# Layer 2's last two attention batches and routing groups in a new order on all engines

**Profiler page.** How to read it: one execution, slowest core, us unless ns; L and a number is a source line. 1 busy time by engine, 2 the same in 40 slices (tenths; PEclk the granted TensorE clock), 3 DMA queues, 4 the chain that set the end, 5 groups by cost and what they waited for, 6 DMA issues and landing times.

```text
span 574.8 us, 13761 instructions
## 1 busy us (share of the span) xinstructions
PE 481.7 (84%) x3220; PEld 388.9 (68%) x3220; DVE 414.7 (72%) x2124; ACT 378.3 (66%) x1475; POOL 304.5 (53%) x368
## 2 busy tenths in 40 slices
PE   3767999999999979988899999999787239999930
PEld 1455777777777767667688988978666228878720
DVE  4889999999899996878887878887688504343403
ACT  1558888888888877655888898987674014453410
POOL 4486566756665832866344443435675612555650
PEclk9779999999999999989999999999899759999985
DMA  5461005721100000000021120000101121223107
GB/s 159 104 185 21 21 25 108 171 85 42 45 5 5 6 7 2 0 1 7 9 77 47 46 78 6 7 7 21 32 28 42 46 64 41 80 60 84 35 34 220
DMA packets 54552, 29.67 MB, mean 52 GB/s; under 512 B 19868, under 2 KB 51428, under 8 KB 54500
## 3 DMA queue, kind: packets, MB, share of 16 engines
q1 hardware_dynamic: 48052, 21.67, 15.0%
q0 software_dynamic: 2560, 4.90, 2.6%
q10 hardware_dynamic: 3888, 2.52, 1.5%
HBM read 16.07 MB, written 10.90 MB: 47 GB/s over the span
## 4 chain that ended last, share of the span: by engine, by line
PE 61%; issue 10%; DVE 8%; POOL 7%; DMA 6%; ACT 5%; SPq 1%; ACTq 0%; DVEq 0%; POOLq 0%
PE psS L900 11%; PE psA L956 9%; PE psS L1210 6%; PE psT L918 4%; PE psQ L871 4%; PE psO L936 4%; PE psQ L855 4%; PE psQ L1200 3%; PE psO L926 2%; DMA slot_rows<-Y,dest_u 2%; PE psO L927 2%; DVE sc L1611 2%; PE psO L1200 1%; PE psA L1200 1%; POOL wide_buf L645 1%
## 5 line engine op out<-in xcount | busy, mean ns | idle before, releaser
L1313 ACT ACTIVATE sc<-sc,negmax 128x97 f32<-128x97 f32 (+3 forms) x512 | 179.0, 354 | 26.9 <-DVE negmax L1611 26.2
L645 POOL TENSOR_TENSOR wide_buf<-bias,mask 128x132 f32<-128x132 f32 (+3 forms) x128 | 101.7, 811 | 88.0 <-DVE pn L1626 74.4
L1611 DVE CUSTOM_DVE_ANT_0 sc<-psS,wide_buf 128x97 f32<-128x97 f32 (+3 forms) x512 | 93.6, 238 | 25.2 <-PE psS L900 22.5
L900 PE MATMUL psS<-kk,qT 128*128 128x194 f32 (+3 forms) x512 | 102.6, 322 | 8.9 <-DVE negmax L1611 8.9
L900 PEld LDWEIGHTS psS<-kk,qT 128*128 128x128 f32 x512 | 80.1, 195 | 30.2 <-issue 26.6
L1313 ACT ACTIVATION_READ_ACCUMULATOR sc<-sc,negmax 128x1 f32 x512 | 97.5, 190 | 0.0
L592 POOL TENSOR_TENSOR qrn<-qssc,half 128x9 f32<-128x9 f32 (+1 forms) x32 | 55.7, 1740 | 41.9 <-DVE qssc L1597 41.8
L1626 DVE TENSOR_TENSOR pn<-sc,rsum 128x128 f32<-128x128 f32 (+3 forms) x128 | 67.1, 524 | 6.0 <-DVE rsum L1620 0.2
L956 PE MATMUL psA<-Wo,OT 128*128 128x128 f32 (+1 forms) x496 | 63.0, 281 | 0.0
L956 PEld LDWEIGHTS psA<-Wo,OT 128*128 128x128 f32 x496 | 59.8, 194 | 0.6 <-issue 0.4
L1638 DVE TENSOR_SCALAR OT<-psO,cols 128x512 f32<-128x512 f32 x64 | 47.6, 744 | 2.0 <-PE psO L936 1.8
(11 more groups left out here) (299 smaller groups left out, 1002.1 us busy)
## 6 DMA issues: line engine op xcount, KB each, us to landing
slot_rows<-empty SPq DMA_DIRECT2D x2, 1390.0 KB, 10.0
vp_u<-vp SPq DMA_DIRECT2D x128, 8.0 KB, 1.8
choice_rows<-zero_row SPq DMA_DIRECT2D x8, 256.0 KB, 2.7
wide_buf<-choice_rows SPq DMA_DIRECT2D x8, 256.0 KB, 5.0
xb<-slot_rows SPq DMA_DIRECT2D x14, 139.0 KB, 2.8
vp_u<-vp SPq DMA_DIRECT2D x64, 16.0 KB, 1.8
eW<-in_L_ffn_W SPq DMA_DIRECT2D x4, 256.0 KB, 3.0
gT<-in_L_ffn_W SPq DMA_DIRECT2D x4, 256.0 KB, 3.1
```

The costliest lines, as they stand in the source:

```text
L645: pool.tensor_tensor(unit_masked(i, u).rearrange("p h e k -> p (h e) k"), unit_bias(layer, u).rearrange("p h e k -> p (h e) k"), mask[laye ...
L900: m = pe.matmul(score_bank(u, h), qT[i][:, h, u].rearrange("p m q -> p (m q)"), kk[i][:, :, 0:w], start=True, stop=True)
L1313: m = act.activation(v, v, ACT.Exp, bias=negmax[:, u, g:g + 1], scale=-1.0, accum_out=psum_row[:, u, g:g + 1])
L1611: dve.tensor_tensor_reduce(sc[u][:, h, e, :], score_bank(u, h)[:, e * WIDTH[u]:(e + 1) * WIDTH[u]], unit_masked(i, u)[:, h, e, :], -1.0, - ...
```

**Starting point.**

| | us |
|---|---|
| median of 3 runs | 577.15 |
| lowest, highest | 575.94, 577.69 |
| the profiled execution's own time | 576.54 |
| its span | 574.8 |

**Computes.**

```python
    x = x + _L0_ffn_ref(_L0_cond_ref(x, ...), ...)
    x = x + _L1_ffn_ref(_L1_cond_ref(x, fside_16xSxS_0, ...), ...)

def _L1_cond_ref(x, attn_bias, mask, ...):
    ...
    sim = jnp.einsum('bhid,bjd->bhij', q, k)
    ...
    attn = jax.nn.softmax(sim, axis=-1)
    out = jnp.einsum('bhij,bjd->bhid', attn, v)
    out = out.transpose(0, 2, 1, 3).reshape(b, n, INNER)
    out = out @ Wo
    return layernorm(out, g_out)

def _L1_ffn_ref(h, gate_w, gate_b, W1, b1, W2, b2):
    ...
    logits = x @ gate_w.T + gate_b
    probs = jax.nn.softmax(logits, axis=-1)
    topk_prob, topk_idx = jax.lax.top_k(probs, K)
    for c in range(K):
        idx = topk_idx[:, c]
        oh = jax.nn.one_hot(idx, E, dtype=jnp.int32)
        pos = jnp.take_along_axis(jnp.cumsum(oh, axis=0) - 1, idx[:, None], axis=1)[:, 0]
        keep = pos < CAP
        buf_idx = jnp.where(keep, idx * CAP + pos, n_slots)
        xbuf = jnp.zeros((n_slots, Dm), x.dtype).at[buf_idx].set(x, mode='drop')
        ...
```

**Patch.**

- GpSimd, batches 12 to 14: the masked biases of the next batch wait again for this batch's weights, as in the batches before (units 0 to 2 after `divide` of unit 0, unit 3 after that of unit 2). The two scatters of a batch are parted: one, `values_set`, the last mask, the other. In batch 15 the scatter of batch 6 stands alone; those of group 1 come after output_rstd(13), and output_rstd(14) stands between those of batches 9 and 10.
- VectorE: the top-two of group 1 moves from batch 14 into batch 15, its logits to the end of unit 0 of batch 14. Batch 15 and what followed it are written out in a new order.
- ScalarE: the last four half-evictions of the outputs (`outputs`, batches 14 and 15), as a biased Identity, and the copies of the projected rows of batches 13 to 15 move there from VectorE.
- TensorE: batch 15 is written out; the projection of batch 14 starts right behind `turn_pair` in two halves of four matmuls, with batch 15's transposes and pair values between.

```diff
--- before.py
+++ after.py
@@ -693,22 +693,19 @@
             def attention_second():
                 def batch(b, i):
                     late = isinstance(b, int) and b >= NB - 4
+                    t = 2 * (b - NB + 4)
                     if not no(b, NB - 1):
-                        if not late:
-                            pool.wait_ge(s["probs_ready"], 4 * (b + NB) + 1)
-                        for u in range(UNITS if late else UNITS - 1):
+                        pool.wait_ge(s["probs_ready"], 4 * (b + NB) + 1)
+                        for u in range(UNITS - 1):
                             mask_bias(1, b + 1, u, 1 - i)
-                    if isinstance(b, int) and b >= NB - 4:
-                        for t in range(2 * (b - NB + 4), min(2 * (b - NB + 5), GROUPS[0][1])):
-                            scatter(t, 0)
+                    if late:
+                        scatter(t, 0)
                     if not no(b, NB - 1):
                         values_set(1, b + 1, 1 - i)
-                        if not late:
-                            pool.wait_ge(s["probs_ready"], 4 * (b + NB) + 3)
-                            mask_bias(1, b + 1, UNITS - 1, 1 - i)
-                    else:
-                        for t in range(GROUPS[1][0], GROUPS[1][1] - 2):
-                            scatter(t, 1)
+                        pool.wait_ge(s["probs_ready"], 4 * (b + NB) + 3)
+                        mask_bias(1, b + 1, UNITS - 1, 1 - i)
+                    if late and not no(b, NB - 1):
+                        scatter(t + 1, 0)
                     if not (no(b, 0) or no(b, 1)):
                         output_rstd(b - 2, i)
                     if no(b, 0):
@@ -717,9 +714,10 @@
                         f_input_rstd(QUADS - 1)
 
                 over(pool, NB, batch, 4, 6)
-                scatter(GROUPS[1][1] - 2, 1)
+                for t in range(GROUPS[1][0], GROUPS[1][1] - 1):
+                    scatter(t, 1)
+                output_rstd(NB - 2, 0)
                 scatter(GROUPS[1][1] - 1, 1)
-                output_rstd(NB - 2, 0)
                 scatter(GROUPS[2][0], 2)
                 output_rstd(NB - 1, 1)
                 for t in range(GROUPS[2][0] + 1, GROUPS[2][1]):
@@ -952,10 +950,16 @@
                     pe.wait_ge(s["scores_ready"], 16 * 2 * NB)
                 elif isinstance(B, int):
                     held(pe, s["y_done"], B)
-                for j in range(8):
+                project_heads_out(layer, b, i, 0, 4)
+                if not (layer == 1 and no(b, NB - 2)):
+                    project_heads_out(layer, b, i, 4, 8)
+
+            def project_heads_out(layer, b, i, j0, j1):
+                for j in range(j0, j1):
                     m = pe.matmul(y_at(layer, b), OT[i][:, j].rearrange("p u q -> p (u q)"),
                                   Wo[layer][:, j, :], start=(j == 0), stop=(j == 7))
-                m.then_inc(s["y_psum"], 1)
+                if j1 == 8:
+                    m.then_inc(s["y_psum"], 1)
 
             def positions(g, h):
                 lo, hi = GROUPS[g]
@@ -1041,6 +1045,9 @@
 
                     if no(b, 1):
                         pe.wait_ge(s["f_o_read"], NB)
+                    if last:
+                        last_batch(B)
+                        return
                     for u in range(UNITS):
                         scores(1, b, u, i)
                         if first and u in (1, 2):
@@ -1054,31 +1061,42 @@
                         if u == 0 and not first:
                             values_pair(B - 1, 1 - i)
                         if u == 1 and not first and not no(b, 1):
-                            project(1, b - 2, i, not last)
+                            project(1, b - 2, i, True)
                         if u == 2 and no(b, NB - 5):
                             pe.wait_ge(s["q_ready"], 2 * (b + NB + 2))
                             positions(0, 1)
-                        if u == 0 and last:
-                            pe.wait_ge(s["q_ready"], 4 * NB)
-                            positions(1, 0)
                         if u == 2 and not first:
                             values(B - 1, 1 - i)
-                        if u == 2 and not first and not last and not no(b, NB - 2):
+                        if u == 2 and not first and not no(b, NB - 2):
                             turn_input(1, b + 2, i)
                         if u == 3:
                             turn_pair(B, i)
-                        if u == 3 and not last and not no(b, NB - 2):
+                        if u == 3 and not no(b, NB - 2):
                             project_in(b + 2, i)
 
+                def last_batch(B):
+                    scores(1, NB - 1, 0, 1)
+                    turn_probs(B - 1, 2, 0)
+                    values_pair(B - 1, 0)
+                    project(1, NB - 3, 1, False)
+                    scores(1, NB - 1, 1, 1)
+                    turn_probs(B - 1, 3, 0)
+                    pe.wait_ge(s["q_ready"], 4 * NB)
+                    positions(1, 0)
+                    scores(1, NB - 1, 2, 1)
+                    values(B - 1, 0)
+                    scores(1, NB - 1, 3, 1)
+                    turn_pair(B, 1)
+                    project(1, NB - 2, 0, False)
+                    turn_probs(B, 2, 1)
+                    values_pair(B, 1)
+                    turn_probs(B, 3, 1)
+                    project_heads_out(1, NB - 2, 0, 4, 8)
+                    values(B, 1)
+                    positions(2, 1)
+                    project(1, NB - 1, 1, False)
+
                 over(pe, NB, batch, 2, 6)
-                B = 2 * NB - 1
-                turn_probs(B, 2, 1)
-                values_pair(B, 1)
-                turn_probs(B, 3, 1)
-                values(B, 1)
-                project(1, NB - 2, 0, False)
-                positions(2, 1)
-                project(1, NB - 1, 1, False)
 
             def gate_rows_T():
 
@@ -1374,8 +1392,11 @@
                     B = b + NB
                     n = 4 * B
                     first, last = no(b, 0), no(b, NB - 1)
+                    if last:
+                        last_batch(B, n)
+                        return
                     for u in range(UNITS):
-                        if u == 0 and not first and not last:
+                        if u == 0 and not first:
                             keys_T(1, b + 1, 1 - i)
                         if u < 2 and not first:
                             weights_T(B - 1, u + 2, 1 - i)
@@ -1384,19 +1405,47 @@
                         weights(n + u, u)
                         if u == 2 and first:
                             keys_T(1, 1, 1)
-                        if u == (2 if first else 1) and not last:
+                        if u == (2 if first else 1):
                             queries(1, b + 1, 1 - i)
-                        if u == 2 and not last and not no(b, NB - 2):
+                        if u == 2 and not no(b, NB - 2):
                             input_T(1, b + 2, i)
                         if u == 1 and no(b, NB - 6):
                             route_exp(0)
                         if u == 1 and no(b, NB - 2):
                             route_exp(1)
 
+                def last_batch(B, n):
+                    weights_T(B - 1, 2, 0)
+                    weights(n, 0)
+                    outputs(B - 1, 0, 0)
+                    weights_T(B - 1, 3, 0)
+                    out_read(NB - 3)
+                    weights(n + 1, 1)
+                    weights(n + 2, 2)
+                    outputs(B - 1, 1, 0)
+                    pair_T(B, 1)
+                    weights(n + 3, 3)
+                    route_exp(2)
+                    weights_T(B, 2, 1)
+                    outputs(B, 0, 1)
+                    weights_T(B, 3, 1)
+                    out_read(NB - 2)
+                    outputs(B, 1, 1)
+                    out_read(NB - 1)
+
                 over(act, NB, batch, 2, 6)
-                weights_T(2 * NB - 1, 2, 1)
-                weights_T(2 * NB - 1, 3, 1)
-                route_exp(2)
+
+            def outputs(B, half_of, i):
+                act.wait_ge(s["out_psum"], 2 * B + half_of + 1)
+                if half_of == 0:
+                    act.wait_ge(s["y_psum"], B - 1)
+                act.activation(OT[i][:, :, 2 * half_of:2 * half_of + 2, :],
+                               psO[:].rearrange("p (u j q) -> p j u q", u=2, q=QB), ACT.Identity,
+                               bias=cols[:, C_VN:C_VN + 1]).then_inc(s["out_ready"], 1)
+
+            def out_read(b):
+                act.wait_ge(s["o_stat"], 2 * (b + NB) + 1)
+                act.copy(Y[:, b, 0:P + EXPERTS], y_at(1, b)).then_inc(s["y_done"], 1)
 
             def route_exp(g):
                 lo, hi = GROUPS[g]
@@ -1671,6 +1720,8 @@
 
             def finish(b, i):
                 dve.wait_ge(s["o_rstd"], b + 1)
+                if isinstance(b, int) and b >= NB - 3:
```

(79 more changed lines are left out.)

**Forecast.** The prediction took batch 13's stalls and the scatter chain ending routing, which the experts wait for, to set the time. Gains of 4.5 + 1 - 0.5 = 5 us gave 571.9 us, range 569.3 to 575.2.

**Outcome.** New time over old: 0.9865, so faster.

| | before | after |
|---|---|---|
| median, us | 577.08 (6 runs) | 569.59 (6 runs) |
| lowest, highest, us | 575.94, 580.75 | 568.13, 571.57 |
| the profiled execution's time, its span, us | 576.54, 574.8 | 568.13, 566.4 |

The ratio of after to before is 0.9865, 95% interval 0.9834 to 0.9896: about 7.8 us faster. The profiled execution of after, at 568.13 us, is the fastest of its six.

What follows compares the result with a forecast made beforehand.

Steps and rivals of the forecast that it cites:

- The path: End of routing: 18 scatters in 25.4 us from batch 7's first; starts 5 to 6 us earlier, not shortened.
- The term that failed: Layer 2's batch 13: both stalls go, 15.65 us falls to about 10.5 to 11.5, giving 4 to 5 us.
- The masks' gate: GpSimd, batches 12 to 14: gating masks, with values after one scatter, removes both stalls; the held division took 3.01 us.
- Batches 14 and 15, put at 1 us: Group 1's top-two moved into batch 15 removes most of TensorE's 2.52 us wait; 1 us net, including evictions on ScalarE.
- The root of batch 14 ahead of batch 10's scatter: On GpSimd, this root may hold the scatter chain for 1 us; entered in the sum as minus 0.5.
- The sum: Whole kernel: 4.5 + 1 - 0.5 = 5 us gained, about 572 us.
- The strongest way to no gain or slower: Gated GpSimd turns late, ScalarE's batch 15 list delays group 2: 578 us; within 0.3% 0.09, slower 0.04.

Runs made afterwards that it cites:

- the second set: The finished kernel, unchanged, profiled and timed again in six runs against the kernel before: 571.46 us, ratio 0.9891, interval 0.9865 to 0.9918.

**Why the prediction had the mechanism and missed sizes and parts.**

**The main cause.** The change makes the kernel about 1.1 to 1.35% faster (ratios 0.9891 and 0.9865 in two sets) mainly because VectorE no longer waits in batch 13 for values that GpSimd prepared behind two tiles of scatters (a tile is one batch's rows, two indirect DMAs). With that one move alone, one tile of scatters ahead of the values instead of two, the kernel before took 571.51 us where it took 576.31, ratio 0.9927: 4.2 us of the 6.3 to 7.8. Batch 13 fell from 15.6 to 11.2 us. From layer 2's first scores to the last scatter this kernel took 189.73 us, no longer than the finished one (190.00 and 190.63), so by these single executions this move could be the whole of it, while the ratios leave about 2 to 3.5 us to the rest.

**The path.** The prediction said that GpSimd's chain of scatters from batch 7 on sets the end, that an earlier start of it moves the end by as much, and that it gets no shorter. Right: batch 7's first scatter moved from 436.58 to 428.80, the last from 461.99 to 453.85, and the chain takes 25.05 us after 25.41 (25.76 in a second execution of the finished kernel). Of these 7.8 and 8.1 us, 2.3 lay in this execution ahead of the changed code; another execution of the same kernel did not have them, and from layer 2's first scores to the last scatter the two took 190.00 and 190.63 us where before took 195.87.

**The term that failed: batch 13, entered in the sum with 4.5 us.** The prediction put the batch at 10.5 to 11.5 us, a gain of 4 to 5. It takes 10.0 us: 5.6 us gained. TensorE's window fell from 15.65 us to 10.02 and TensorE was busy in all of it; the granted clock rose from 0.89 to 1.00. What went was a 2.48 us wait, a division held 2.3 us beyond its 0.69, and the lower clock behind the standstill (16 matmuls in 3.26 us instead of 2.02).

**The masks' gate, named as the other half of the cure, was credited wrongly.** The gate makes GpSimd hold back the next batch's masked biases (the masks) until VectorE's divisions are done. The 512-element division was held because the wait for the values had pushed it into the run of four masks. With the values moved and the masks left ungated it took 0.69 us, and the stall moved to a 128-element one (2.36 us instead of 0.29), for which TensorE stood still 1.23 us at most instead of 3.84. Gating alone gave 2.0 us (ratio 0.9966). Taking the gate out of the finished kernel cost nothing: ratio 0.9863 without it, 0.9865 and 0.9891 with it. The gate keeps VectorE free of the masks and makes GpSimd later by about as much.

**Batches 14 and 15, put at 1 us.** Moving group 1's top-two out of batch 14, together with the evictions on ScalarE, was to bring 1 us net. From its first scores to those of batch 15, batch 14 went from 10.4 to 8.7 us, 1.7 us, nearly all of it TensorE's wait ahead of batch 15 (2.52 to 0.93 us). Measured from layer 2's first scores, the slots of group 1 (batches 7 to 10) were written 7.9 us earlier, not 5 to 6 (170.0 to 162.2), but GpSimd began to use them only 5.5 us earlier: it was still busy with batch 6's scatters and the root of batch 13 (the inverse square root that its rows are normalized with). That surplus on VectorE brought nothing. The evictions on ScalarE brought nothing that can be seen either: with them back on VectorE the kernel had ratio 0.9892.

**The root of batch 14 ahead of batch 10's scatter, entered in the sum with a loss of 0.5 us, cost no wait.** Its variance was ready at 434.35, and GpSimd came to the root at 436.49. What mattered was the root next to it, which the prediction passed over: that of batch 13 now comes ahead of group 1's scatters. With GpSimd's old order around the roots, and all else as after, VectorE waited 4.42 us for it, the slots of group 2 (batches 11 to 13) came late, and the kernel took 573.28 us against 577.48, ratio 0.9924 instead of 0.9865 and 0.9891. This is the likely reason, too, why the parts don't add up. The edits on GpSimd in batches 12 to 14 alone gave 3.9 us and all the rest alone 1.7, together 5.6, while the whole gives 6.3 to 7.8. The first part opens a wait in batch 15 (2.73 us on VectorE, 3.27 on TensorE, then 16 projection matmuls in 3.99 us instead of 2.02) that the second removes. It is the gate that opens it: with the values moved and the masks left ungated, VectorE waited 0.51 us there, TensorE 1.04, and the matmuls took 2.12.

**The sum.** The forecast was 571.9 us, a gain of about 5. The sum was 4.5 + 1 - 0.5; measured were 5.6 for batch 13, 1.7 for batch 14, no loss for the root, and about 1.8 us given back by batch 12 (10.4 to 11.0 us, 0.6) and by GpSimd's start on batch 7 (9.0 us after batch 15's first scores before, 10.1 after, 1.2). That is 5.5 us for the start of the chain, and from layer 2's first scores to the last scatter the traces show 5.2 to 5.9. The medians gave 7.5 us in the first set and 5.5 in the second (571.46 against 576.95). So the forecast total came near the second set, partly because terms that it lacks or had too small offset each other, and fell 2 us or more short of the first. Where the 2 us between that stretch and the larger ratio come from is not settled; ahead of and behind the stretch nothing was changed, and single executions differ there by as much.

**The strongest way to no gain or slower**, GpSimd turning late under the gate, was real in part: with the gate alone a second wait for the values, 1.97 us, opened in batch 14. Since the values moved ahead of the second tile in the same change, it did not appear in the finished kernel.

**What to carry to other kernels.**

When an engine mixes long issues (here pairs of indirect DMAs) with a short operation that another engine waits for, put the short one ahead of them; one such move gave 4.2 us here. Time each part of a change by itself: the gate, which looked like half of the cure, brought nothing beside that move. After a stall is removed, read the next stretch for waits that now open: here a root behind two tiles of scatters, worth about 2 to 3 us with the gate in. And where a serial chain on one engine sets the end, as here, see when the chain really starts, not when its input is ready: the slots came 7.9 us earlier, the chain 5.5.

**What the runs showed of the hardware.**

A VectorE operation on two SBUF tensors took longer beside a run of GpSimd tensor operations, and lasted until that run had ended: the 512-element division that began at 404.63 in before, 0.5 us into four masks of 2.98 us, took 3.01 us instead of 0.69, and a 128-element one that began 0.78 us into such a run took 2.36 us instead of 0.29 with the values moved alone. The Trainium skill, page "SBUF — State Buffer", section "SBUF: two separate sides", says that a VectorE operation with two SBUF inputs and a GpSimd operation that reads SBUF lock a shared pair of ports, and that whichever starts first gets it "for the whole instruction". That the one holds up the other, the traces here show; the 512-element division was held over the masks still to come in the run, at least two of the four, and not only over the one under way.

It did not always fall on VectorE. Before's batch 12 had the same four masks from 392.29, and there the masks took longer; VectorE's timeline and GpSimd's:

```profile
392.62 0.69 DVE L1626 TENSOR_TENSOR pn<-sc,rsum 128x512 f32<-128x512 f32 x1
...
392.29 3.62 POOL L645 TENSOR_TENSOR wide_buf<-bias,mask 128x132 f32<-128x132 f32 x4
```

The division took its usual 0.69 us, and the masks 3.62 us, 0.64 more than in batch 13. The runs don't show what decides which of the two gives way.

TensorE's clock fell behind its long standstills. In before's batch 13:

```profile
407.75 0.63 PE L918 MATMUL psT<-ident,pn 128*128 128x128 f32 x4 [3.84 <-issue]
408.21 3.26 PE L956 MATMUL psA<-Wo,OT 128*128 128x136 f32 x16
```

Behind this standstill of 3.84 us the 16 projection matmuls took 3.26 us, at a mean granted clock of 0.59. Behind one of 3.27 us, in the kernel with both edits on GpSimd, they took 3.99 us at 0.50, the lower of its two levels (1.2 GHz of 2.4). Where TensorE had been busy ahead of them, as in before's batch 12, they took 2.02 us at 1.00.
